# Filler products on TensorE up to the first values, RWKV inputs mixed once, and query products on two row halves

**Profile.** One profiled execution on the slowest core, in us unless ns is written; L12 is line 12 of the kernel. 1 busy time (PEld: TensorE's weight loads), 2 busy tenths in 40 slices (PEclk: granted clock), 3 DMA queues, 4 the chain that ended last, 5 costly groups with the idle time before them and its releaser, 6 DMA issues. The chain is left out here.

```text
span 320.8 us, 5110 instructions; the slowest of 8 cores (315.7 to 320.8 us)
## 1 busy us (share of the span) xinstructions
PE 278.7 (87%) x1759; PEld 177.9 (55%) x1759; DVE 193.1 (60%) x589; ACT 149.8 (47%) x291; POOL 76.5 (24%) x76
## 2 busy tenths in 40 slices
PE   0899998978996899799998899896998988998886
PEld 0435544534554566565665657554666665556765
DVE  3128466756574897567787953968892965202370
ACT  2124544423332365453655573535566565754522
POOL 4317666643211310001249500100000002000030
PEclk9987999989587999899999999999999999999999
DMA  7943574776379588300100000000000000000000
GB/s 230 133 56 61 71 102 64 98 99 91 54 99 117 83 113 112 76 1 6 66 1 3 1 1 2 0 3 0 2 2 1 3 0 3 0 3 0 2 16 16
DMA packets 7977, 14.37 MB, mean 45 GB/s; under 512 B 1130, under 2 KB 2026, under 8 KB 7946
## 3 DMA queue, kind: packets, MB, share of 16 engines
q1 hardware_dynamic: 7104, 12.26, 25.6%
q0 software_dynamic: 272, 0.56, 1.3%
q10 hardware_dynamic: 576, 1.23, 1.2%
HBM read 4.22 MB, written 0.26 MB: 14 GB/s over the span
## 5 line engine op out<-in xcount | busy, mean ns | idle before, releaser
L907 ACT ACTIVATE probs<-b_ps 128x512 f32<-128x512 f32 (+1 forms) x160 | 86.5, 555 | 98.7 <-PE b_ps L681 57.0
L652 PE MATMUL a_ps<-k,q 121*128 121x512 f32 (+2 forms) x192 | 77.6, 431 | 11.8 <-DVE mx L1082 8.6
L1079 DVE CUSTOM_DVE_ANT_0 a_ps<-a_ps,future_strip 128x128 f32<-128x128 f32 (+3 forms) x128 | 62.2, 499 | 29.6 <-PE a_ps L652 27.9
L676 PE MATMUL b_ps<-q,k 123*128 123x256 f32 x320 | 72.2, 313 | 6.8 <-DMA q<-m_parts 5.3
L676 PEld LDWEIGHTS b_ps<-q,k 123*128 123x128 f32 x320 | 55.4, 198 | 20.2 <-issue 7.1
L1082 DVE TENSOR_REDUCE mx<-a_ps 128x1 f32<-128x512 f32 x64 | 44.0, 688 | 23.0 <-PE a_ps L652 22.0
L652 PEld LDWEIGHTS a_ps<-k,q 121*128 121x128 f32 x192 | 36.9, 200 | 36.8 <-DVE mx L1082 15.8
L700 PE MATMUL acc<-probs,v_all 128*32 128x256 f32 (+1 forms) x640 | 40.9, 370 | 0.0
L1235 POOL TENSOR_TENSOR rstd<-var_eps,half_neg 128x2 f32<-128x2 f32 (+1 forms) x10 | 8.3, 829 | 107.6 <-DVE var_eps L1011 107.5
L1251 POOL TENSOR_TENSOR rope<-rope_f,rope 128x512 fp32r<-128x512 f32 x14 | 17.9, 1277 | 40.3 <-ACT rope L885 40.3
L700 PEld LDWEIGHTS acc<-probs,v_all 128*32 128x32 f32 x640 | 16.5, 110 | 12.5 <-issue 0.7
(11 more groups left out here) (196 smaller groups left out, 357.7 us busy)
## 6 DMA issues: line engine op xcount, KB each, us to landing
q<-rope SPq DMA_DIRECT2D x12, 256.0 KB
q<-cont SPq DMA_DIRECT2D x24, 64.0 KB
k<-cont SPq DMA_DIRECT2D x24, 64.0 KB
k<-rope SPq DMA_DIRECT2D x6, 256.0 KB, 6.7
k<-probs SPq DMA_DIRECT2D x6, 256.0 KB, 5.7
table<-rope_table SPq DMA_DIRECT2D x2, 512.0 KB, 11.2
w_early<-early ACTq DMA_DIRECT2D x1, 832.0 KB, 7.6
xs<-x SPq DMA_DIRECT2D x2, 256.0 KB, 8.7
```

The lines of the kernel that those rows point to most:

```text
L652: nc.tensor.matmul(a_ps[n % A_RING][:, 0:wide], q_stack[i // HB][0:FLAG_ROW + 1, HG * g + h, i % HB * P:(i % HB + 1) * P], k_stack[kh][0:F ...
L676: ins = nc.tensor.matmul(ps[:, hh * Q:(hh + 1) * Q], k_stack[j // HB][0:NROW, h, j % HB * P:(j % HB + 1) * P], q_stack[c * Q // H][0:NROW, ...
L907: nc.scalar.activation(dst, src, ACT.Exp, scale=SCALE).then_inc(probs_ready, 1)
L1079: ins = nc.vector.tensor_tensor_reduce(ps, ps, future_strip[:, H - width:H], 1.0, NEVER, ALU.add, ALU.max, accum_out=dst)
```

**Timings so far.**

- time, median of 3: 319.51 us
- profiled execution: 322.71 us
- its span (core 2, slowest): 320.8 us
- spans of the 8 cores: 315.7 to 320.8 us
- mean granted clock of the cores: 0.957 to 0.973
- TensorE busy: 278.7 us (87%)
- VectorE busy: 193.1 us (60%)
- ScalarE busy: 149.8 us (47%)
- GpSimd busy: 76.5 us (24%)

**Reference program.**

```python
# x is (4, 1024, 128); all in float32
x = x + attention(layernorm(x))      # latent attention: 16 heads, content 8 + rope 32 wide
x = x + ffn(layernorm(x))            # ternary weights, 128 -> 512 -> gelu -> 128
x = x + rwkv(layernorm(x))
x = x + ffn(layernorm(x))

# attention, its projections
kv_c = x @ W_kv                      # 32 wide, then RMS norm and g_kv
q_c = x @ W_q                        # 64 wide
k_content, v = kv_c @ W_kdec, kv_c @ W_vdec
q_content, q_rope = q_c @ W_qdec, q_c @ W_qrope
k_rope = x @ W_krope
# causal softmax of the scores, values, W_o

# rwkv, its projections
xs = x shifted by one token
xm = x * time_mix + xs * (1.0 - time_mix)
k, v, r = xm @ Wk.T, xm @ Wv.T, xm @ Wr.T
k = exp(minimum(k, 60)); kv = k * v
wkv, wk = decayed sums over the tokens of kv and of k
out = (sigmoid(r) * wkv / wk) @ Wo.T
```

**Modification.**

- Mask products without a reader (`warm`) are written to acc, which is not in use until the first values: 14 before the first transpose, 4 behind it, 3 in the second rope round, 6 behind the transpose of the second half, and 3 ahead of each piece from number 14 to the first values. TensorE now waits for the masks at its start instead of at the first step.
- The latent query is made twice, on rows 0 to 63 and 64 to 127; its raw rope product reads the first copy, the swapped one the second. The second half's latent keys lie on rows 32 to 63 instead of 0 to 31.
- The RWKV input is mixed once, by ScalarE (times 1 - mix, one token on) and VectorE (times mix, added), and each of k, v, r takes one matmul instead of two; GpSimd's scaled weights are gone.
- `place` orders free banks by when their reader stood in the order, instead of by when they were last taken.

```diff
+WARM_FROM = 14
...
+    tasks = [(("ln", name), 0), (("turn", name), 6), (("mix", name), 7), (("rk", u), 8), (("rv", u), 9), (("scan", u), 12)]
...
-        ("flag_rows",), ("turn", "pro0"), ("turned", "pro0"), ("kv", 0), ("kv_mean", 0), ("qT", 0), ("qT_copy", 0),
+        ("flag_rows",), ("warm", "load", 14), ("turn", "pro0"), ("warm", "turn0", 4), ("turned", "pro0"), ("kv", 0), ("kv_mean", 0), ("qT", 0), ("qT_copy", 0),
...
-        2: [("ln_apply", "pro1"), ("v", 0), ("v_copy", 0)], 3: [("turn", "pro1"), ("turned", "pro1")], 4: [("kv", 1), ("kv_mean", 1)],
+        2: [("ln_apply", "pro1"), ("v", 0), ("v_copy", 0)], 3: [("turn", "pro1"), ("warm", "turn1", 6), ("turned", "pro1")], 4: [("kv", 1), ("kv_mean", 1)],
...
+        if t == 2:
+            order.append(("warm", "first", 3))
...
+    spread, started = [], False
     for job in order:
+        started = started or job[0] == "values"
+        if job[0] == "piece" and WARM_FROM <= job[1] and not started:
+            spread.append(("warm", job, 3))
...
+def reader_of(job):
+    kind, *at = job
+    if kind == "turn" and at[0].startswith("rwkv"):
+        return ("mix", *at)
+    return (READ_BY[kind], *at)
...
-            oldest = sorted(open_, key=lambda b: last_use[b])
+            oldest = sorted(open_, key=lambda b: (read_at[reader_of(holds[b])] if holds[b] is not None and is_free(b) else last_use[b]))
...
+        read_at[job] = len(order)
...
-                give(nc.tensor.matmul(ps[Q0:P, :], w_q, xT[k], start=True, stop=True), "qT", k)
+                give(nc.tensor.matmul(ps[:, :], w_q, xT[k], start=True, stop=True), "qT", k)
...
-                rows = slice(Q0, P) if x_ == 0 else slice(0, KVR)
...
-                w = w_qdec if x_ == 0 else w_kdec
-                give(nc.tensor.matmul(ps[:, :], w, qkvT[k][rows, :], start=True, stop=True), "content", k, x_)
+                w, src = (w_qdec, qT[k][Q0:P, :]) if x_ == 0 else (w_kdec[k * KVR:(k + 1) * KVR, :], kvT[k])
+                give(nc.tensor.matmul(ps[:, :], w, src, start=True, stop=True), "content", k, x_)
...
-                w, src = (w_qrope, qkvT[k][Q0:P, :]) if x_ == 0 else (w_krope, xT[k])
+                w, src = (w_qrope, qT[k]) if x_ == 0 else (w_krope, xT[k])
+                half = slice(0, P) if x_ == 1 else slice(0, Q0) if kind == "raw" else slice(Q0, P)
                 ps = take(kind, u)
                 start = g * RW + (P // 2 if kind == "swapped" else 0)
-                give(nc.tensor.matmul(ps[:, :], w[:, start:start + P], src, start=True, stop=True), kind, u)
+                give(nc.tensor.matmul(ps[:, :], w[half, start:start + P], src[half, :], start=True, stop=True), kind, u)
...
-                pe.wait_ge(edge_moved, u + 1)
-                pe.wait_ge(mix_ready, 3)
+                pe.wait_ge(late_in, 16)
                 ps = take(name, u)
-                cols = slice(n * C, (n + 1) * C)
-                nc.tensor.matmul(ps[:, 0:W], w_own[:, cols], xw[u][:, 1:1 + W], start=True, stop=False)
-                give(nc.tensor.matmul(ps[:, 0:W], w_former[:, cols], xw[u][:, 0:W], start=False, stop=True), name, u)
+                give(nc.tensor.matmul(ps[:, 0:W], w_kvr[n], xw[u][:, 1:1 + W], start=True, stop=True), name, u)
...
+            def warm(_, times):
+
+                for n in range(times):
+                    nc.tensor.matmul(acc[:, 0:Q].rearrange("p (h q) -> p h q", h=2), ident_b[:],
+                                     future_rows[:].unsqueeze(1).broadcast_to([P, 2, P]), start=True, stop=True)
...
+            pe.wait_ge(masks_ready, 2)
...
-                    freed(nc.scalar.activation(xw[u][:, 1:1 + W], ps[:, 0:W], ACT.Copy), "turn", name)
+                    act.wait_ge(mix_ready, 1)
                     if u == 0:
-                        nc.scalar.activation(xw[0][:, 0:1], flag, ACT.Copy, scale=0.0).then_inc(edge_moved, 1)
+                        nc.scalar.activation(xw[0][:, 1:2], flag, ACT.Copy, scale=0.0)
                     else:
-                        last = xw[u - 1][:, widths[u - 1]:widths[u - 1] + 1]
-                        read(act, "turn", f"rwkv_{u - 1}")
-                        nc.scalar.activation(xw[u][:, 0:1], last, ACT.Copy,
-                                             scale=flag if u == 1 else 1.0).then_inc(edge_moved, 1)
+                        act.wait_ge(edge_moved, u)
+                        nc.scalar.activation(xw[u][:, 1:2], xw[u][:, 0:1], ACT.Copy, scale=unmix[:, 0:1])
+                    ins = nc.scalar.activation(xw[u][:, 2:1 + W], ps[:, 0:W - 1], ACT.Copy, scale=unmix[:, 0:1])
+                    if u + 1 < len(UNITS):
+                        ins = nc.scalar.activation(xw[u + 1][:, 0:1], ps[:, W - 1:W], ACT.Copy, scale=flag if u == 0 else 1.0)
+                    ins.then_inc(edge_moved, 1)
...
-                freed(nc.scalar.activation(qkvT[k][Q0:P, :], ps[Q0:P, :], ACT.Copy), "qT", k)
+                freed(nc.scalar.activation(qT[k], ps[:, :], ACT.Copy), "qT", k)
...
+            def mix(name):
+
+                u = int(name[-1])
+                W = widths[u]
+                dve.wait_ge(edge_moved, u + 1)
+                ps = full(dve, "turn", name)
+                freed(nc.vector.scalar_tensor_tensor(xw[u][:, 1:1 + W], ps[:, 0:W], mix_col, xw[u][:, 1:1 + W],
+                                                     ALU.mult, ALU.add), "turn", name)
...
-            def mix_weights():
-
-
-                pool.wait_ge(b_full, FIRST_STEP[G * NCHUNK // 2])
+            def set_unmix():
+
                 pool.wait_ge(late_in, 16)
                 nc.gpsimd.tensor_scalar(unmix[:], mix_col, -1.0, 1.0, ALU.mult, ALU.add).then_inc(mix_ready, 1)
-                pool.wait_ge(mix_ready, 1)
-                w = w_late[:, LATE_AT["wk"].start:LATE_AT["wr"].stop]
-                nc.gpsimd.tensor_scalar(w_own, w, mix_col, None, ALU.mult).then_inc(mix_ready, 1)
-                nc.gpsimd.tensor_scalar(w_former, w, unmix[:, 0:1], None, ALU.mult).then_inc(mix_ready, 1)
```

More of the change, by code:

```diff
@@ L70 @@
 RW = P + P // 2
-EARLY = dict(w_kv=KVR, w_q=QR, w_dec=P, w_vdec=P, w_qrope=G * RW, w_krope=G * RW, w_o=C)
+EARLY = dict(w_kv=KVR, w_q=2 * QR, w_dec=P, w_vdec=P, w_qrope=G * RW, w_krope=G * RW, w_o=C)
 CONST = dict(ident=P, future_t=P, low_mask=1, flag=1, g=1)
@@ L118, in rwkv @@
     name = f"rwkv_{u}"
-    tasks = [(("ln", name), 0), (("turn", name), 6), (("rk", u), 8), (("rv", u), 9), (("scan", u), 12)]
+    tasks = [(("ln", name), 0), (("turn", name), 6), (("mix", name), 7), (("rk", u), 8), (("rv", u), 9), (("scan", u), 12)]
     return tasks if u == 0 else tasks + [(("rr", u), 12), (("ratio", u), 16), (("rwkv_out", u), 20)]
@@ L225, in make_order @@
     put(n - 2, ("rates",))
-    put(n, ("ternary_load",), ("mix_weights",))
+    put(n, ("ternary_load",), ("unmix",))
     put(n + 6, ("ternary",))
@@ L251, in make_order @@
             order.append(("values", (n - 3) // 2))
-        if n == 0:
-            order.append(("setup",))
     last = NSTAGE - 1
@@ L258, in make_order @@
     order += [("gelu_table",)] + straight(ffn(2, 1)[:2]) + [("mlp", 2, 1), ("ffn_out", 2, 1), ("mlp", 1, 2), ("ffn_add", 2, 1)]
-    order += straight(rwkv(2)[:4]) + [("rr", 2), ("tanh", 2), ("ffn_out", 1, 2), *straight(rwkv(2)[4:5]), ("ratio", 2), ("ffn_add", 1, 2),
+    order += straight(rwkv(2)[:5]) + [("rr", 2), ("tanh", 2), ("ffn_out", 1, 2), *straight(rwkv(2)[5:6]), ("ratio", 2), ("ffn_add", 1, 2),
                                       ("store", 1)]
-    order += [("gelu_table", 2)] + straight(rwkv(2)[7:] + ffn(2, 2)) + [("store", 2)]
-    spread = []
+    order += [("gelu_table", 2)] + straight(rwkv(2)[8:] + ffn(2, 2)) + [("store", 2)]
+    spread, started = [], False
     for job in order:
+        started = started or job[0] == "values"
+        if job[0] == "piece" and WARM_FROM <= job[1] and not started:
+            spread.append(("warm", job, 3))
         if job in FILL_BEFORE:
@@ L291, in place @@
     last_use = [-1] * NSHARED
-    order, emitted = [], set()
+    order, emitted, read_at = [], set(), {}
     def emit(job):
@@ L299, in is_free @@
         def is_free(b):
-            return holds[b] is None or (READ_BY[holds[b][0]], *holds[b][1:]) in emitted
+            return holds[b] is None or reader_of(holds[b]) in emitted
         if job[0] in READ_BY:
-            oldest = sorted(open_, key=lambda b: last_use[b])
+            oldest = sorted(open_, key=lambda b: (read_at[reader_of(holds[b])] if holds[b] is not None and is_free(b) else last_use[b]))
             bank = next((b for b in oldest if is_free(b)), oldest[0])
@@ L306, in emit @@
                 kind, *at = holds[bank]
-                reader = (READ_BY[kind], *at)
+                reader = reader_of(holds[bank])
                 if kind == "content":
@@ L360, in under @@
                 return [place.enter_context(nc.sbuf_tensor(name, shape, F32))[:] for name, *shape in buffers]
-        hid, xf_even, xf_odd, kmin, ek, kv, w12_sb, above, below, w_own, w_former, wk0, wk, er, mixed = under(
```

(52 more changed lines are left out.)

**Effect.** Run time went down by 1.3%.

The changed kernel takes 315.56 us (median of 4 runs, 314.83 to 317.53) against 320.59 us for the kernel before beside it (4 runs, 319.33 to 322.56): a ratio of 0.9866, 95% interval 0.9816 to 0.9915. The medians lie 5.0 us apart and the ratio stands for 4.3 us, where 9.5 us were forecast (319.5 to 310). Some executions of these kernels are several per cent slower, mostly with a lower clock on one die, which is half of the chip; ratios and times leave them out.

The account below looks back on a forecast made before the run. The prediction took TensorE, partly at half clock, to bound the stretch touched: 319.5 - 4 (early fillers) - 3 (later half-level stretches) - 2 (row halves) - 1.5 (mixing once) + 1 (filler cost) gives 310 us, range 304 to 316.

Parts of the forecast that it names:

- The fillers at the start and behind the transposes: Work from 8.5 to 17.6 and 21 to 28.5 us runs nearly twice as fast; about 4 us remain after VectorE's and GpSimd's chains.
- The half-level stretches from 80 to 92 and 100 to 104 us: Fillers holding the clock there give about 4 us more, some returning as waits for the maxima; 3 us in the sum.
- The query products on two row halves: Query products may overlap, one slot in four over eight pairs: about 4 us of TensorE, 2 us on the path.
- Mixing once: Drops ten RWKV products, 3.8 us of TensorE; against it VectorE's mixing and about 0.2 us in the tail; net 1.5 us.
- Fillers where TensorE does not wait: Some fifty warm products, where TensorE doesn't wait, cost up to 2 us; the sum adds 1 us.
- The new order of banks: Adds waits, as one part of the strongest way to the other side, 322 us; chance of slower 0.04.

**Why the prediction was right in direction and wrong in size.**

The main cause of the gain is the mixing of the RWKV input before the products, in place of two products for each of k, v and r. With it alone the kernel took 317.95 us, a ratio of 0.9894 (0.9856 to 0.9933), of the whole change's 0.9866 (0.9816 to 0.9915). The traces place it. Of the sixteen stages of attention (a stage runs from one read-out of the accumulator to the next), the one into which the first RWKV unit is woven went from 18.7 to 17.0 us, and TensorE's busy time in it from 16.29 to 14.59 us. The one with the second unit went from 16.7 to 15.7 us; the tail grew by 0.4 us (34.55 to 34.95). These lengths, like all marks below, are of the median core. The rest of the gain, 2.1 us, is there by the second read-out (96.7 us for 98.8), and row halves, bank order and fillers share it in a way that the runs do not separate.

Point by point:

- The fillers at the start and behind the transposes were to let the work up to 28.5 us run at full clock, and 4 us of that were to remain. **This is the step that failed.** The work did run faster: four matmuls of 512 columns took 1.88 us on core 3, where they had taken 3.37 us there and 3.78 us on core 2. But by the transposes of the second half of x nothing was left (31.8 us, before 31.4). The prediction allowed for the other engines' chains in a lump and did not ask what VectorE's next job needs. VectorE takes its jobs in order, and the next one, the statistics of the second half, needs a load that lands at 23 to 24 us. Before, VectorE came to it at 24.18 us on core 3, 1.0 us after the landing (0.0 to 2.9 us over the cores), and never waited. Now it came 3.7 us sooner and waited 3.17 us (3.0 to 3.7 us over the cores). TensorE then stood 2.21 us behind VectorE, and its clock went to half level there, on all eight cores; before, only two had half level at this place. With that load issued earlier and nothing else changed, the wait and the half level were gone, the transposes began at 27.2 us, and the median core's span fell from 311.8 to 306.4 us; the time was 313.44 us, a ratio of 0.9777 (0.9687 to 0.9868). So the forecast 4 us at the transposes are there once the load does not hold them (31.4 to 27.2 us). But 1.8 us of these 4.2 came without a single filler too (29.6 us), and no run tells how the rest divides.
- The half-level stretches from 80 to 92 and 100 to 104 us were to give about 4 us more, part of which was to return as waits for the maxima: 3 in the sum. **This term failed too.** The first stretch did go, and the fillers are worth 3.3 us there: from the first step to the first values the changed kernel takes 12.6 us with them and 15.9 us without. What is around it takes this back. Up to the first step the kernel with fillers is 1.8 us behind the one without, and from the first read-out to the second it is 1.1 us slower (12.8 for 11.7). The transfer of the maxima does not come sooner, so TensorE waits 3.2 to 3.6 us for it with fillers and 2.1 to 2.6 without. Without any filler the changed kernel took 316.43 us, a ratio of 0.9867 beside 0.9866; the fillers alone on the kernel before gave 1.0022 (0.9981 to 1.0063). So 7 us of the forecast 9.5 were put down to fillers that are worth nothing measurable here; by the traces they may be worth 0.7 us.
- The query products on two row halves were to overlap in one slot of four, 2 us on the path. They overlap fully where they do: products of 64 rows on different halves start together and the pair takes 1.13 us instead of 1.98. Five of eight pairs did so with the halves alone, which is about the forecast 4 us of TensorE. The Trainium skill, TensorEngine Tiling (Array Packing), section Key Properties, says that different tiles can load weights and multiply in parallel; this trace agrees, with 14.69 us as the start of both. The forecast reached this from a row that does not show it, which is luck. It took four content matmuls in 2.91 us at half clock for an overlap. But the clock fell in the middle of that row (0.71 in its window): the first two start 0.53 us apart, the last two 0.81. On core 3, at full clock, the four took 2.17 us and four of the query products' 1.98, so nothing overlapped. In time the halves gave less than was forecast: alone 0.9986 (0.9938 to 1.0034). The first step came 1.6 us sooner and the first values only 0.8, with more half clock in between.
- Mixing once was to give 1.5 us net. The mechanism was right and the term too small: 1.7 + 1.0 - 0.4 = 2.3 us by the traces, for TensorE's saved time in those stages was gained nearly in full. In the times the mixing alone shows 3.4 us (0.0106 of 320.28 us), whose interval has room for 2.3; the traces put 0.9 us more into the stage behind the first unit, where the clock fell on 4 cores instead of 7, and whether that is the mixing's doing is open.
- Fillers where TensorE does not wait were to cost up to 2 us. No run separates this cost from the others. The trace has 75 fillers with 13.0 us of modelled busy time, 48 of them between 67 and 85 us.
- The new order of banks was named only as a risk, for the waits that it might add. Alone it took one away, 1.65 us of TensorE ahead of the first step, on all eight cores. The ratio, 0.9977 (0.992 to 1.0035), does not show that it helps.

The sum was thus near in its term for the mixing, where TensorE is the bound engine, and too high in the three before it, where it counted too much of the time that TensorE saves as time that the kernel saves. That 315.56 us still lies in the stated range of 304 to 316 us, by 0.4 us, is owed to the mixing and not to the fillers that the forecast rested on. For the two stages behind 195 us that hold the first two RWKV units, where TensorE is busy 85 to 87% of the time at full clock and no transfer is waited for, time saved on TensorE and time saved in the stage agree to 0.2 us.

**What to carry to other kernels.**

Before a gain on one engine is counted, look along the other engines' order for the next job that needs something with a fixed time of arrival. A load that is never waited for in the profile before has a slack, here 1.0 us on core 3, and a gain ahead of it that is larger than the slack turns into a wait. Fillers that hold TensorE's clock may bring nothing: here they took the time at half level from 23.9 to 13.7 us, and the kernel's time did not move. They won where TensorE's own work came next, and lost it again where TensorE next stood for a load or a transfer. Take work from the bound engine first where it has neither waits nor a low clock, since there nearly all of it came through.

**What the runs showed of the hardware.**

- Two f32 products of 64 rows each, with their weights and data on different row halves and their outputs in different banks, start within 0.01 us of each other. Each shows as two matmuls, of 0.69 and 0.59 us, whether the other half works or not: the pair of products takes 1.13 us, one alone 1.12. Where the second had to wait for a bank (77.67 and 79.22 us on core 3) they did not overlap and took 1.12 and 1.09 us. The two content products, of 32 and of 64 rows on other parts of the array, did not overlap either: 1.12 us at 15.75 and 1.12 us at 16.80. Why not, no run shows.
- The granted clock in the windows reads 1.00 from the start, yet the first products run at half speed: fourteen mask products took 3.15 us at 5.41 and sixteen took 1.91 us in the tail of the kernel before. The Trainium skill, TensorE: Matmul & The Clock Gate, Part 1: The HAM clock gate, says that the throttled state is the default and that activity releases it, which fits. A reader who goes by the clock column alone misses the slow start; the durations of like products show it.
- A wait does not always bring the half level. The same wait of 2.4 us, 215 to 225 us into the kernel before, came with 3.4 us of half level on seven cores and with none on core 2, where that stage took 17.4 us instead of 18.8 to 18.9. And on cores 0 and 2 of that kernel the clock fell at 21.4 and 21.7 us, though TensorE had not stood waiting since 10 us.
- A higher mean clock need not be a shorter time: cores at 0.972 to 0.983 with fillers and at 0.956 to 0.962 without both gave 311.8 us on the median core.
